# A tuned one-core block with its instructions put in another order on four engines

## What was changed

No instruction is altered in its operands, but their order is, on GpSimd, ScalarE, TensorE and VectorE. A second switch of ScalarE's function table is added for `softplus_exp(3)` and `softplus_ln(3)`, which now come after the silus of groups 0 and 1, and one dummy product (`keep_busy(1)`) on TensorE. The weights' conversions on ScalarE come earlier; on VectorE the calls `weights_low` and others with two operands in SBUF stand away from the places where GpSimd computes a power. The diff, cut where groups 2 and 3 are in their later stages:

```diff
@@ -366,20 +366,20 @@
 nc.gpsimd.memset(warm[:], 0.0).then_inc(warm_set, 1)
 nc.gpsimd.memset(ones[:], 1.0).then_inc(ones_set, 1)
 pool.wait_ge(pool_step, step(nc.gpsimd.memset(neg_half[:], -0.5)))
+n_rows(2)
 row_length(0)
 row_length(1)
-n_rows(2)
 n_rows(3)
 row_length(2)
+row_length(3)
 rstd_pow(1, 0)
 rstd_pow(2, 0)
 rstd_pow(1, 1)
-row_length(3)
 rstd_pow(2, 1)
 rstd_pow(1, 2)
+rstd_pow(1, 3)
 rstd_pow(2, 2)
 shift(2)
-rstd_pow(1, 3)
 rstd_pow(2, 3)
 shift(3)
 rstd_pow(3, 0)
@@ -512,66 +512,67 @@
 n_high(0)
 n_high(1)
 weights_high(0)
+root(2)
+weights_scaled(1)
+weights_high(1)
 relu_sums(0, [0])
-root(2)
+root(3)
 relu_sums(0, [1])
+weights_high(2)
 relu_sums(0, [2])
-root(3)
+n_high(2)
 relu_sums(0, [3])
+attn_weights_high()
+n_high(3)
 relu_sums(0, [4])
-attn_weights_high()
 relu_sums(0, [5])
-n_high(2)
 z_size(0)
-n_high(3)
-z_positive(0)
+nc.scalar.preload_act_table_set("natural_log_exp_and_others")
+softplus_exp(0)
 relu_sums(0, [6])
 relu_sums(0, [7])
-nc.scalar.preload_act_table_set("natural_log_exp_and_others")
-softplus_exp(0)
 softplus_ln(0)
+z_positive(0)
 relu_sums(1, [0])
+z_size(1)
 relu_sums(1, [1])
-z_size(1)
 softplus_exp(1)
 relu_sums(1, [2])
 softplus_ln(1)
+z_positive(1)
 relu_sums(1, [3])
-z_positive(1)
+weights_scaled(2)
 relu_sums(1, [4])
 relu_sums(1, [5])
-weights_scaled(1)
+z_size(2)
+softplus_exp(2)
+z_positive(2)
 relu_sums(1, [6])
-weights_high(1)
 relu_sums(1, [7])
-z_size(2)
+softplus_ln(2)
 a_high(0)
-softplus_exp(2)
-z_size(3)
-z_positive(2)
-softplus_exp(3)
-softplus_ln(2)
-softplus_ln(3)
 nc.scalar.preload_act_table_set("silu_and_others")
 silu(0, [0])
+z_size(3)
 silu(0, [1])
-z_positive(3)
 a_high(1)
 silu(0, [2])
 up_hi(0, 0)
 silu(0, [3])
-weights_high(2)
+up_hi(0, 1)
+z_positive(3)
 silu(1, [0])
-up_hi(0, 1)
+silu(1, [1])
 up_hi(0, 2)
-silu(1, [1])
-weights_scaled(2)
 up_hi(0, 3)
+up_hi(1, 0)
 silu(1, [2])
 silu(1, [3])
+nc.scalar.preload_act_table_set("natural_log_exp_and_others")
+softplus_exp(3)
+softplus_ln(3)
 nc.scalar.preload_act_table_set("gelu_and_others")
 gelu(0, 0, [0])
-up_hi(1, 0)
 gelu(0, 0, [1])
 up_hi(1, 1)
 up_hi(1, 2)
@@ -581,38 +582,38 @@
 gelu(0, 1, [0])
 gelu(0, 1, [1])
 gelu(0, 1, [2])
+gelu(0, 1, [3])
+gelu(1, 0, [0])
 norm2(2)
-gelu(0, 1, [3])
-a_high(2)
-gelu(1, 0, [0])
 gelu(1, 0, [1])
 gelu(1, 0, [2])
-silu(2, [0])
+a_high(2)
+norm2(3)
 gelu(1, 0, [3])
 gelu(1, 1, [0])
-norm2(3)
+silu(2, [0])
 silu(2, [1])
+a_high(3)
 gelu(1, 1, [1])
-a_high(3)
 silu(2, [2])
 silu(2, [3])
 up_hi(2, 0)
 up_hi(2, 1)
+gelu(1, 1, [2])
 up_hi(2, 2)
-gelu(1, 1, [2])
 gelu(1, 1, [3])
 up_hi(2, 3)
 silu(3, [0])
 silu(3, [1])
 gelu(0, 2, [0])
-up_hi(3, 0)
 silu(3, [2])
 silu(3, [3])
+up_hi(3, 0)
 up_hi(3, 1)
 up_hi(3, 2)
 gelu(0, 2, [1])
+gelu(0, 2, [2])
 up_hi(3, 3)
-gelu(0, 2, [2])
 gelu(0, 2, [3])
 gelu(0, 3, [0])
 gelu(0, 3, [1])
@@ -821,6 +822,7 @@
 
 def ffn(general):
 
+    counter(3)
     up(0, general, [0])
     up(0, general, [1])
     a_transpose(1)
@@ -828,13 +830,14 @@
     up(0, general, [3])
     attn_data(2)
     up(1, general, [0])
+    up(1, general, [1])
     attn_data(3)
-    up(1, general, [1])
-    attn_counter(2)
     up(1, general, [2])
     up(1, general, [3])
     hidden(0, 0, general, [0])
     hidden(0, 0, general, [1])
+    attn_counter(2)
+    attn_counter(3)
     hidden(0, 0, general, [2])
     hidden(0, 0, general, [3])
     hidden(0, 1, general, [0])
@@ -842,17 +845,16 @@
     hidden(0, 1, general, [2])
     hidden(0, 1, general, [3])
     hidden(1, 0, general, [0])
-    a_transpose(2)
-    attn_counter(3)
     hidden(1, 0, general, [1])
     hidden(1, 0, general, [2])
+    a_transpose(2)
     hidden(1, 0, general, [3])
+    hidden(1, 1, general, [0])
     up(2, general, [0])
-    hidden(1, 1, general, [0])
+    up(2, general, [1])
+    a_transpose(3)
     hidden(1, 1, general, [1])
-    up(2, general, [1])
     down(0, general)
-    a_transpose(3)
     up(2, general, [2])
     up(2, general, [3])
     hidden(1, 1, general, [2])
@@ -897,37 +899,37 @@
 keep_busy(WARM_UP)
 keep_busy(2)
 n_transpose(0)
+keep_busy(1)
 n_transpose(1)
+sim_half(0, 1, 0)
 sim_half(0, 0, 0)
 sim_half(0, 0, 1)
-sim_half(0, 1, 0)
 sim_half(0, 1, 1)
+n_transpose(2)
 similarity(0, [2])
 similarity(0, [3])
+n_transpose(3)
 similarity(0, [4])
 similarity(0, [5])
-n_transpose(2)
 counter(0)
-n_transpose(3)
 similarity(0, [6])
 similarity(0, [7])
 attn_data(0)
+attn_data(1)
+flag_total()
 similarity(1, [0])
+counter(1)
 similarity(1, [1])
-flag_total()
-attn_data(1)
-counter(1)
 similarity(1, [2])
 attn_counter(0)
 similarity(1, [3])
 similarity(1, [4])
 similarity(1, [5])
+counter(2)
+attn_counter(1)
 similarity(1, [6])
 similarity(1, [7])
-attn_counter(1)
-counter(2)
 a_transpose(0)
-counter(3)
 with pe.If(flag_value() == 0):
     ffn(False)
 with pe.Else():
@@ -1200,143 +1202,143 @@
 inverse_root(1)
 n_rows(1)
 n_low(0)
+ln0(2)
 n_low(1)
-ln0(2)
-attn_weights()
 inverse_root(2)
 ln0(3)
+weights_rest(0)
+columns()
 inverse_root(3)
+attn_weights()
+weights_low(0)
+weights_rest(4)
+weights_low(1)
 weights_rest(3)
+n_low(2)
+n_low(3)
+attn_weights_low()
 weights_rest(2)
-columns()
 weights_rest(1)
-weights_rest(0)
-n_low(2)
-attn_weights_low()
-n_low(3)
-weights_rest(4)
 weights_rest(5)
+weights_low(2)
+flag_out()
 scale_data(0)
-weights_high(3)
-flag_out()
 softplus_sum(0)
 scale_data(1)
 softplus_hi(0)
 softplus_low(0)
-weights_low(0)
+weights_high(3)
 attn_moments(0)
-weights_high(4)
+softplus_sum(1)
 residual(0)
-softplus_sum(1)
-moments2(0)
 softplus_hi(1)
 softplus_low(1)
+moments2(0)
+attn_moments(1)
 norm2(0)
-attn_moments(1)
-weights_low(1)
 residual(1)
+moments2(1)
 a_low(0)
-moments2(1)
-weights_high(5)
 softplus_sum(2)
 norm2(1)
+gate(0, 0)
 softplus_hi(2)
-gate(0, 0)
 gate(0, 1)
-softplus_low(2)
 a_low(1)
 gate(0, 2)
+gate(0, 3)
 gate_low(0, 0)
-gate(0, 3)
-scale_data(2)
+gate_low(0, 1)
 gate(1, 0)
-gate_low(0, 1)
 gate(1, 1)
 gate_low(0, 2)
+scale_data(2)
+softplus_low(2)
 gate_low(0, 3)
+gate(1, 2)
+scale_data(3)
+gate(1, 3)
+softplus_sum(3)
+softplus_hi(3)
+softplus_low(3)
 attn_moments(2)
-weights_low(2)
-residual(2)
-gate(1, 2)
-gate(1, 3)
+weights_high(4)
 gate_low(1, 0)
 gate_low(1, 1)
 gate_low(1, 2)
-scale_data(3)
 gate_low(1, 3)
 hid_low(0, 0, [0])
-softplus_sum(3)
+attn_moments(3)
 hid_low(0, 0, [1])
+residual(2)
 hid_low(0, 0, [2])
+hid_low(0, 0, [3])
 moments2(2)
 weights_low(3)
-hid_low(0, 0, [3])
 hid_low(0, 1, [0])
-softplus_hi(3)
-softplus_low(3)
+hid_low(0, 1, [1])
+residual(3)
+hid_low(0, 1, [2])
+moments2(3)
+hid_low(0, 1, [3])
+weights_high(5)
 weights_low(4)
-hid_low(0, 1, [1])
 a_low(2)
-attn_moments(3)
-hid_low(0, 1, [2])
-hid_low(0, 1, [3])
-residual(3)
-moments2(3)
 hid_low(1, 0, [0])
 hid_low(1, 0, [1])
-weights_low(5)
-gate(2, 0)
 hid_low(1, 0, [2])
 hid_low(1, 0, [3])
+weights_low(5)
 hid_low(1, 1, [0])
+gate(2, 0)
...
```

More of the change, by code:

```diff
@@ L1264, in _ @@
             gate_low(1, 2)
-            scale_data(3)
             gate_low(1, 3)
             hid_low(0, 0, [0])
-            softplus_sum(3)
+            attn_moments(3)
             hid_low(0, 0, [1])
+            residual(2)
             hid_low(0, 0, [2])
+            hid_low(0, 0, [3])
             moments2(2)
             weights_low(3)
-            hid_low(0, 0, [3])
             hid_low(0, 1, [0])
-            softplus_hi(3)
-            softplus_low(3)
+            hid_low(0, 1, [1])
[4 more added lines that the diff above has]
+            weights_high(5)
             weights_low(4)
-            hid_low(0, 1, [1])
             a_low(2)
-            attn_moments(3)
-            hid_low(0, 1, [2])
-            hid_low(0, 1, [3])
-            residual(3)
-            moments2(3)
             hid_low(1, 0, [0])
             hid_low(1, 0, [1])
-            weights_low(5)
-            gate(2, 0)
             hid_low(1, 0, [2])
             hid_low(1, 0, [3])
+            weights_low(5)
             hid_low(1, 1, [0])
+            gate(2, 0)
             gate(2, 1)
             hid_low(1, 1, [1])
+            a_low(3)
             ffn_out(0)
-            a_low(3)
             gate(2, 2)
@@ L1299, in _ @@
             gate_low(2, 1)
+            hid_low(1, 1, [2])
             gate_low(2, 2)
-            hid_low(1, 1, [2])
             gate_low(2, 3)
+            hid_low(1, 1, [3])
             gate(3, 0)
-            hid_low(1, 1, [3])
             gate(3, 1)
@@ L1307, in _ @@
             gate(3, 2)
+            gate_low(3, 0)
             gate(3, 3)
             hid_low(0, 2, [0])
-            gate_low(3, 0)
             gate_low(3, 1)
@@ L1315, in _ @@
             hid_low(0, 2, [1])
+            result(0)
             hid_low(0, 2, [2])
@@ L1319, in _ @@
             ffn_moments(1)
+            result(1)
             hid_low(0, 3, [1])
@@ L1324, in _ @@
             hid_low(1, 2, [1])
-            result(0)
-            result(1)
             hid_low(1, 2, [2])
             hid_low(1, 2, [3])
-            hid_low(1, 3, [0], 0)
             ffn_out(2)
             ffn_moments(2)
```

(3 more changed lines are left out.)

## The computation

```python
# x: 2 x 1024 tokens of 128 float32 features
x = x + layernorm(attn(layernorm(x)))
x = x + layernorm(ffn(layernorm(x)))

def attn(data):                       # both halves of 1024 tokens apart
    sq = sum(data * data, -1)
    normed = data * rsqrt(max(sq, 1e-12))
    sim = normed @ normed.T           # 1024 x 1024
    counter = sum(relu(sim), -1)
    counter = softplus(counter @ W1 + b1)
    return concat([data, counter], -1) @ W2

def ffn(x):                           # 128 -> 512 -> 512 -> 512 -> 128
    h = silu(x @ w1.T * s1) * (x @ w2.T * s2)
    h = gelu(h @ h1.T * sh1)
    h = gelu(h @ h2.T * sh2)
    return h @ w3.T * s3
```

## The kernel as it stood

| | |
|---|---|
| time, median of 3 runs (lowest, highest) | 140.84 us (139.61, 141.25) |
| the profiled execution: its own time, its span | 139.06 us, 137.3 us |
| TensorE (PE) busy | 121.5 us, 89% |
| VectorE (DVE) busy | 119.4 us, 87% |
| ScalarE (ACT) busy | 106.2 us, 77% |
| GpSimd (POOL) busy | 23.8 us, 17% |

### Profiler output for the unedited kernel

One profiled execution on the slowest core, in us unless ns is written; L12 is line 12 of the kernel. 1 busy time (PEld: TensorE's weight loads), 2 busy tenths in 40 slices (PEclk: granted clock), 3 DMA queues, 4 the chain that ended last, 5 costly groups with the idle time before them and its releaser, 6 DMA issues.

```text
span 137.3 us, 2416 instructions
## 1 busy us (share of the span) xinstructions
PE 121.5 (89%) x756; PEld 64.6 (47%) x756; DVE 119.4 (87%) x386; ACT 106.2 (77%) x185; POOL 23.8 (17%) x40
## 2 busy tenths in 40 slices
PE   6978999999972999997998999999999999999800
PEld 2333375653461356442445446645644444778600
DVE  0979899998988999979997999999999984988880
ACT  3137899999999789998759769888797777857720
POOL 2010830004342300220070440000000340003000
PEclk9999999999998699999999999999999999999975
DMA  4899300000000000000000000000000000210102
GB/s 158 246 315 403 106 0 5 0 0 2 0 5 0 0 0 0 2 0 0 0 5 0 0 0 0 5 0 0 0 5 5 0 0 0 99 54 20 61 5 81
DMA packets 3757, 5.43 MB, mean 40 GB/s; under 512 B 416, under 2 KB 1824, under 8 KB 3744
## 3 DMA queue, kind: packets, MB, share of 16 engines
q1 hardware_dynamic: 3744, 5.25, 11.5%
HBM read 4.20 MB, written 1.05 MB: 38 GB/s over the span
## 4 chain that ended last, share of the span: by engine, by line
PE 45%; DVE 23%; ACT 16%; issue 5%; POOL 5%; DMA 2%; DVEq 0%; POOLq 0%
PE ps_two L730 14%; PE ps_two L733 14%; POOL rstd L338 5%; DVE stats L950 4%; PE ps_up L730 3%; ACT silu_f L479 3%; PE ps_up L733 3%; ACT relu_sink L413 2%; DVE x L1033 2%; DMA x<-data 2%; PE ps_up L661 2%; DVE mv L953 2%; DVE nrm L983 2%; ACT ho_hi L491 2%; DVE ho_lo L1080 1%
## 5 line engine op out<-in xcount | busy, mean ns | idle before, releaser
L338 POOL TENSOR_TENSOR rstd<-base,neg_half 128x4 f32<-128x4 f32 x11 | 16.2, 1477 | 88.0 <-DVE base L960 88.0
L730 PE MATMUL ps_two<-he_hi,w_hi 128*128 128x512 f16 (+1 forms) x80 | 25.4, 336 | 0.3
L733 PE MATMUL ps_two<-he_lo,w_his 128*128 128x512 f16 (+1 forms) x80 | 25.4, 337 | 0.0
L730 PE MATMUL ps_two<-ho_hi,w_hi 128*128 128x512 f16 x64 | 24.2, 379 | 0.8 <-DVE ho_lo L1080 0.8
L733 PE MATMUL ps_two<-ho_lo,w_his 128*128 128x512 f16 x64 | 24.3, 379 | 0.0
L506 ACT ACTIVATE gelu_f<-ps_two,colk 128x512 f32<-128x512 f32 (+1 forms) x36 | 22.8, 634 | 0.0
L413 ACT ACTIVATE relu_sink<-ps_up 128x1024 f32<-128x1024 f32 x16 | 16.3, 1022 | 1.4 <-PE ps_up L663 1.2
L502 ACT ACTIVATE ho_hi<-ps_two,colk 128x512 f16<-128x512 f32 (+1 forms) x20 | 12.0, 599 | 6.5 <-PE ps_two L733 6.3
L730 PE MATMUL ps_up<-a_hi,w_hi 128*128 128x512 f16 x32 | 13.1, 409 | 3.9 <-DVE a_lo L1057 3.5
L502 ACT ACTIVATE he_hi<-ps_two,colk 128x512 f16<-128x512 f32 x16 | 11.0, 684 | 4.7 <-PE ps_two L733 4.7
L1052 DVE CUSTOM_DVE_ANT_0 ho_lo<-gelu_f,ho_hi 128x512 f16<-128x512 f32 (+1 forms) x20 | 11.2, 581 | 2.8 <-ACT gelu_f L506 2.7
(11 more groups left out here) (129 smaller groups left out, 246.3 us busy)
## 6 DMA issues: line engine op xcount, KB each, us to landing
wf<-h_w SPq DMA_DIRECT2D x2, 1024.0 KB, 9.4
x<-data SPq DMA_DIRECT2D x4, 256.0 KB, 3.3
wf<-up_w SPq DMA_DIRECT2D x1, 512.0 KB, 5.3
out<-x SPq DMA_DIRECT2D x2, 256.0 KB, 2.0
out<-x SPq DMA_DIRECT2D x4, 128.0 KB, 1.7
wf<-w_w SPq DMA_DIRECT2D x1, 256.0 KB, 10.7
aw<-attn_w SPq DMA_DIRECT2D x1, 128.0 KB, 3.9
ident<-identity SPq DMA_DIRECT2D x1, 64.0 KB, 3.1
```

The costliest lines, as they stand in the source:

```text
L338: nc.gpsimd.tensor_tensor(rstd[:, n - 1, g], base[:, n - 1, g], neg_half[:, 0:GT], ALU.pow).then_inc(rstd_ready[n], 1)
L730: nc.tensor.matmul(dst, w_hi[:, w], hi, start=first, stop=False)
L733: return nc.tensor.matmul(dst, w_for_lo, lo, start=False, stop=last)
```

## Timing with the edit

The edit saved 0.69% of the run time.

| | before | after |
|---|---|---|
| time, median of 20 runs each (lowest, highest) | 140.22 us (138.68, 141.55) | 138.81 us (137.98, 139.53) |
| ratio to the kernel before, 95% interval | | 0.9931 [0.9906, 0.9955] |
| the profiled execution: its own time, its span | 139.06 us, 137.3 us | 138.26 us, 136.4 us |
| PE, DVE, ACT, POOL busy, us | 121.5, 119.4, 106.2, 23.8 | 120.0, 119.3, 107.0, 24.3 |

The ratio (0.7% faster) leaves out the longest executions of the kernel before, so it says less than the two medians (1.0%) do.

The account below looks back on a forecast made before the run. TensorE was taken to bound most of the kernel, with the start of the first up projection setting the time. The terms -1.8 - 1.3 + 1.1 gave -2.0 us, so 138.8 us, range 135.8 to 141.5 us.

Parts of the forecast that it names:

- The first up projection would start 1.8 us earlier: Start of up(0) on TensorE: about 1.8 us earlier, from weight conversions moved into ScalarE's idle time and w_lo moved away.
- The term inside it: GpSimd's power in the chain to the first up projection, 1.92 us beside w_lo: 0.8 us less in the new order.
- The gap and the low clock would remain: Before up(0), TensorE's 3.48 us idle gap and the 0.64 clock from 44 to 48 us (about 1.4 us) stay.
- Later waits of TensorE would shrink by 1.3 us: 56 to 75 us: powers off w_lo and norm2(2), norm2(3) behind more gelus close about 1.3 of 1.35 us idle.
- a net loss of 1.1 us from the table switch: ScalarE between last silu and first gelu: second switch 1.28 us, exp(3) and ln(3) 1.2 us, against 1.9 us conversions gone.
- The sum, -2.0 us: Whole kernel: -1.8 - 1.3 + 1.1 = -2.0 us, so 138.8 us.
- The likeliest class: Whole kernel's time: faster by over 1% at 0.50, within 1% at 0.33, slower by over 1% at 0.17.
- The way to a slower time: attn_counter(3) ahead of hidden(0, 0, [2]) stalls TensorE 3.5 us; with only 1.8 us won, the time is 142.5 us.

## Looking back

### Why the prediction was right in direction and wrong on the way

The main cause of the measured gain is that an inverse root on GpSimd (a power) no longer stands behind a `w_lo` instruction of VectorE where VectorE itself waits for that root. In the kernel before, VectorE waits 2.4 us in four waits for these powers ahead of its residual sums, and the two longest are for powers that begin beside a `w_lo`. VectorE's timeline before:

```profile
39.52 1.22 DVE L1142 SCALAR_TENSOR_TENSOR w_lo<-wf,w_hi 128x1024 f16<-128x1024 f32 x1
41.64 1.13 DVE L1033 SCALAR_TENSOR_TENSOR x<-ps_two,rstd,x 128x128 f32<-128x128 f32 x4 [0.90 <-POOL rstd L338]
...
57.17 1.22 DVE L1142 SCALAR_TENSOR_TENSOR w_lo<-wf,w_hi 128x1024 f16<-128x1024 f32 x1
59.28 1.13 DVE L1033 SCALAR_TENSOR_TENSOR x<-ps_row,rstd,x 128x128 f32<-128x128 f32 x4 [0.90 <-POOL rstd L338]
```

In the kernel after VectorE does not wait for a power ahead of any of these sums; the first of the two sums above is now:

```profile
41.43 1.13 DVE L1035 SCALAR_TENSOR_TENSOR x<-ps_two,rstd,x 128x128 f32<-128x128 f32 x4
```

Two waits, 1.2 us in all, are now at the output sums, from 100 to 124 us, where TensorE is busy for 23.85 of 24 us. Three runs show the cause. With the `w_lo` beside the first power turned into an equally long reduction with one operand, the old order took 0.993 [0.986, 0.9998] of its time, as much as the whole reordering gave, and this at no higher a clock (138.92 and 138.51 us at a mean of 0.966 and 0.967). With three `w_lo` treated so it took 0.987 [0.979, 0.9945]. With that one power made to come 1.0 us later in the new order the gain was gone: 1.0125 [1.006, 1.019], and in the one execution whose clock did not fall it took 140.01 us, where the median of the kernel before was 140.23 us.

The Trainium skill, page "SBUF — State Buffer", section "Who interferes with whom", says that a VectorE instruction with two SBUF inputs contends with a GpSimd instruction that reads SBUF, that the first to issue holds the shared ports for the whole instruction, and that a reduction does not contend. The trace agrees: beside a `w_lo` of 1.22 us the power took 1.91 us, beside the reduction of 1.21 us it took 1.01 us.

Point by point, by what the prediction said:

- **The first up projection would start 1.8 us earlier. This step failed**: it starts 1.04 us later, 44.79 us in place of 43.75 us (0.7 us later if counted from the landing of the first data, which came 0.34 us later in that execution). The term inside it was right: the power fell from 1.92 to 1.03 us. The conversions, though, went into idle time of ScalarE only in small part (from 8 to 16 us it is busy for 6.43 us in place of 5.86 us). Three more of them, 1.05 us each, stand ahead of or between the first relu sums, and the sixth sum ends at 23.4 us where it ended at 19.5 us; a further one was moved to 35.61 us, where two others had been taken away; `softplus_sum(0)` starts at 29.40 us where it started at 26.59 us. And two `w_lo` were put beside GpSimd's normalised rows, 2.74 us in place of 1.73 us, for which TensorE waits 1.27 us. With these two replaced by reductions the time fell from 0.993 to 0.985 of that of the kernel before. The up projection then started at 44.07 us, still not earlier than before the change, so the rest of the miss lies elsewhere, by the rows in the moved conversions; no run took those away.
- **The gap and the low clock would remain. This failed as well**: the gap shrank to 0.82 us and the granted clock stayed at 1.00. From the start of the up projection to that of the first hidden layer it took 11.88 us before and 9.47 us after: 1.7 us less for eight products at 0.215 us each and not 0.43 us, and 0.67 us for `attn_counter(2)`, which moved behind. The clock alone is no cause: with dummy products ahead of the up projection in the old order its first products ran at full clock and the time did not change (1.002; 139.55 and 139.82 us against 139.99 us in the two executions whose mean clock was 0.98), since TensorE then waited for VectorE's `norm2(1)`. That normalisation begins 0.28 us after the start of the up projection in the kernel after and 2.23 us after it in the kernel before, so only in the kernel after did the full clock meet operands that were ready.
- **Later waits of TensorE would shrink by 1.3 us against a net loss of 1.1 us from the table switch.** The mechanisms were right. The 1.1 us was put without a stated reason: the terms named beside it, 1.28 us for the switch and 1.2 us for two functions less 1.9 us of conversions, come to 0.6 us. The three old waits (0.48, 0.33 and 0.54 us) are gone, and behind the second switch TensorE waits 0.82 us in front of `attn_counter(3)`. Together TensorE's idle time between 56 and 75 us fell from 1.35 to 0.82 us: 0.5 us won net, where the prediction had 0.2 us.
- **The sum, -2.0 us**, was about twice the measured ratio, which is 0.7% or 1.0 us. That the median after, 138.81 us, meets the 138.8 us of the prediction is in good part luck: the starting value was 140.84 us from three runs, where 20 runs gave 140.22 us, and two large misses nearly cancel. The start of the up projection came 1.04 us later in place of 1.8 us earlier, and the stretch from there to the first hidden layer, for which nothing was forecast, became 2.41 us shorter; so the first hidden layer starts 1.37 us earlier. The likeliest class was given as faster by over 1%; measured was faster, but within 1%.
- **The way to a slower time** was named rightly as a wait at `attn_counter(3)`, and it came to 0.82 us and not 3.5 us.

What stays open: why the two halves of the new order do not add up. The new order behind the up projection alone made the old kernel slower (1.015), the new order ahead of it alone did nothing (0.999), both together gave 0.993. The traces show waits in either half, but no run took them apart. Open, too, is what the clock is worth in the new order. In all 20 executions of the kernel after its mean over the span was 0.977 to 0.989. With the power made later, three executions at 0.960 to 0.971 took 1.6 to 2.7 us more than the one at 0.983; with the new order ahead of the up projection alone, four at 0.971 to 0.974 took 141.22 to 141.71 us and six at 0.981 to 0.989 took 139.37 to 140.60 us. So a part of the gain may be that the clock stays up, and no run tested that by itself.

### What to carry to other kernels

Before an instruction is moved away from a collision, look at what it will stand beside in its new place: here `w_lo` left a power that VectorE waited for and met rows that TensorE waited for, and that took back about as much as the change won. An operation that is replaced by an equally long one without the collision measures what the collision costs, without touching any order. And in the old order a halved clock cost next to nothing, because VectorE, and not TensorE's products, ended the wait behind it: before counting such a loss, fill the gap with dummy products, see whether the time moves, and look in the trace whether the clock did stay up, as here it fell at the next wait.

### What the runs showed of the hardware that was not expected

- A power of 128x4 elements took 1.01 us beside a reduction of 1.21 us, 1.04 us beside four 0.28 us instructions with two SBUF operands, 1.38 us where it began with 0.52 us left of a 0.69 us conversion with one operand, and 1.91 us where it began with 1.05 us left of a `w_lo` of 1.22 us. These figures fit a wait for the end of the running instruction, not a share of the speed; the conversions show that one operand does not exempt an instruction.
- The dummy products kept the clock at full speed only as long as nothing else stopped TensorE: in the profiled execution, after a wait of 1.51 us, it was 0.57 from 48 to 52 us.
